# The last experts stage of a four-layer network as one stream over its chunks of tokens

## The diff under test

The general stage is replaced by one of its own for these experts. TensorE makes the hidden tiles of the next chunk's first expert ahead of the last expert's output matmuls. The sum, the gates and the turned gates have two buffers each. The sum begins with the first expert's weighted result. The gates are turned after the fifth expert of their own chunk; the bias term is one matmul with the turned gates into the bank in which the four sums are then turned by matmuls with the identity, which add to it. This total of a chunk is made after the second expert of the next chunk, and VectorE adds it to `x` ahead of its fourth expert. Each chunk of `x` goes out in a DMA of its own once it is stored. The loop's body holds two chunks, with the first and the last chunk outside it.

```diff
-def add_to_x(core):
...
-def wide_experts(core):
...
+def wide_expert_stage(core, out):
+    nc, w, ps, const = core.nc, core.pack(7), core.ps, core.const
+    NE, DEPTH = 8, 4
+    PER = NE * DEPTH
+    OUT, SUM, GTURN = 2, 4, 5
+    gates = core.gate(NE)
+    with stage_scope(nc) as ctx:
+        sb = lambda n, shape: ctx.enter_context(nc.sbuf_tensor(f"experts4_{n}", shape, F32))
+        sem = lambda n: nc.alloc_semaphore("experts4_" + n)
+        hs = sb("hidden", [P, 2 * DEPTH, CHUNK])
+        acc = sb("acc", [P, 2, 4, P])
+        g = sb("gate", [P, 2, 4, NE])
+        gt = sb("gate_turned", [P, 2, CHUNK])
+        s = {n: sem(n) for n in ["set", "g_ready", "gt_done", "gt_ready", "h_done", "h_ready", "y_done", "y_added",
+                                 "sum_done", "stored", "sent"]}
+        block = ctx.enter_context(nc.Block())
+        def chunks(eng, one):
+            one(0, 0, True, False)
+            with eng.Fori(0, NCHUNK // 2 - 1) as i:
+                one(i * 2 + 1, 1, False, False)
+                one(i * 2 + 2, 0, False, False)
+            one(NCHUNK - 1, 1, False, True)
+        @block.sync
+        def _(sp):
+            for c in range(NCHUNK):
+                cols = slice(c * CHUNK, (c + 1) * CHUNK)
+                sp.wait_ge(s["stored"], c + 1)
+                sp.dma_start(out[:, cols], core.x[:, cols]).then_inc(s["sent"], 16)
+            sp.wait_ge(s["sent"], 16 * NCHUNK)
+        @block.gpsimd
+        def _(pool):
+            pool.memset(gt[:, :, :], 0.0).then_inc(s["set"], 1)
+            def one(c, p, first, last):
+                past(pool, s["y_added"], (c - 1) * NE)
+                past(pool, s["gt_done"], c - 1)
+                pool.tensor_copy(g[:, p, :, :], gates[:, bass.ds(c * 4, 4), :]).then_inc(s["g_ready"], 1)
+            chunks(pool, one)
+        @block.tensor
+        def _(pe):
+            wait_pack(pe, core, 7)
+            def hidden(c, e):
+                for f in range(DEPTH):
+                    past(pe, s["h_ready"], c * PER + (e * DEPTH + f - 1))
+                    pe.matmul(ps[:, f % 2, :], w("W1", (e * DEPTH + f) * P, P), core.a[:, tok(c * CHUNK, CHUNK)],
+                              start=True, stop=True).then_inc(s["h_done"], 1)
+            def output(c, e):
+                past(pe, s["y_added"], c * NE + (e - 1))
+                pe.wait_ge(s["h_ready"], c * PER + (e + 1) * DEPTH)
+                for t in range(4):
+                    for f in range(DEPTH):
+                        last = pe.matmul(ps[:, OUT + e % 2, t * P:(t + 1) * P],
+                                         hs[:, e % 2 * DEPTH + f, t * P:(t + 1) * P],
+                                         w("W2", (e * DEPTH + f) * P, P), start=(f == 0), stop=(f == DEPTH - 1))
+                last.then_inc(s["y_done"], 1)
+            def gates_turn(c, p):
+                pe.wait_ge(s["g_ready"], c + 1)
+                past(pe, s["gt_ready"], c)
+                for t in range(4):
+                    last = pe.transpose(ps[0:NE, GTURN, t * P:(t + 1) * P], g[:, p, t, :], const("ident"))
+                last.then_inc(s["gt_done"], 1)
+            def total(c, p):
+                pe.wait_ge(s["y_added"], c * NE + NE)
+                pe.wait_ge(s["gt_ready"], c + 1)
+                past(pe, s["stored"], c)
+                pe.matmul(ps[:, SUM, :], w("b2"), gt[:, p, :], start=True, stop=False, skip_group_check=True)
+                for t in range(4):
+                    last = pe.matmul(ps[:, SUM, t * P:(t + 1) * P], acc[:, p, t, :], const("ident"), start=False,
+                                     stop=True, skip_group_check=True)
+                last.then_inc(s["sum_done"], 1)
+            def one(c, p, first, last):
+                for e in range(NE):
+                    if e + 1 < NE:
+                        hidden(c, e + 1)
+                    elif not last:
+                        hidden(c + 1, 0)
+                    output(c, e)
+                    if e == 1 and not first:
+                        total(c - 1, 1 - p)
+                    if e == 4:
+                        gates_turn(c, p)
+                if last:
+                    total(c, p)
+            hidden(0, 0)
+            chunks(pe, one)
+        @block.scalar
+        def _(act):
+            wait_pack(act, core, 7)
+            act.wait_ge(s["set"], 1)
+            def one(c, p, first, last):
+                for e in range(NE):
+                    past(act, s["y_done"], c * NE + (e - 1))
+                    for f in range(DEPTH):
+                        j = e * DEPTH + f
+                        act.wait_ge(s["h_done"], c * PER + (j + 1))
+                        act.activation(hs[:, e % 2 * DEPTH + f, :], ps[:, f % 2, :], ACT.Gelu,
+                                       bias=w("b1", j, 1)).then_inc(s["h_ready"], 1)
+                    if e == 5:
+                        act.wait_ge(s["gt_done"], c + 1)
+                        past(act, s["sum_done"], c - 1)
+                        act.activation(gt[0:NE, p, :], ps[0:NE, GTURN, :], ACT.Copy).then_inc(s["gt_ready"], 1)
+            chunks(act, one)
+        @block.vector
+        def _(dve):
+            def add(c, p, e):
+                dve.wait_ge(s["y_done"], c * NE + (e + 1))
+                past(dve, s["y_added"], c * NE + e)
+                for t in range(4):
+                    y, gate = ps[:, OUT + e % 2, t * P:(t + 1) * P], g[:, p, t, e:e + 1]
+                    if e == 0:
+                        last = dve.tensor_scalar(acc[:, p, t, :], y, gate, None, ALU.mult)
+                    else:
+                        last = dve.scalar_tensor_tensor(out=acc[:, p, t, :], in0=y, scalar=gate, in1=acc[:, p, t, :],
+                                                        op0=ALU.mult, op1=ALU.add)
+                last.then_inc(s["y_added"], 1)
+            def store(c):
+                dve.wait_ge(s["sum_done"], c + 1)
+                xs = core.x[:, tok(c * CHUNK, CHUNK)]
+                dve.tensor_tensor(xs, ps[:, SUM, :], xs, ALU.add).then_inc(s["stored"], 1)
+            def one(c, p, first, last):
+                dve.wait_ge(s["g_ready"], c + 1)
+                past(dve, s["sum_done"], c - 1)
+                for e in range(NE):
+                    if e == 3 and not first:
+                        store(c - 1)
+                    add(c, p, e)
+                if last:
+                    store(c)
+            chunks(dve, one)
...
-def layer3_ffn(core):
-    w = core.pack(7)
+def layer3_ffn(core, out):
     extra, gate_fn, act_fn, pe_first = cosine_gates(core)
     router_stage(core, "route4", 7, core.a, 8, lambda b: b["comp"][:, :], gate_fn, core.gate(8), extra=extra,
                  act_fn=act_fn, pe_first=pe_first)
-    expert_stage(core, "experts4", 7, 8, core.gate(8), wide_experts(core),
-                 lambda e, f, lo, n: w("W2", (e * 4 + f) * P, P), 4, lambda e: (4 * e, 0, P), b2=w("b2", rows=8),
-                 finish=add_to_x(core), n_hidden=32)
+    wide_expert_stage(core, out)
 def program(nc, dram, out):
...
             (6, lambda: attention_stage(core, "attn3", NB, 4, 16, plain_attention(core, 6),
                                         next_load=lambda sp: load_pack(sp, core, dram, 7))),
             (7, lambda: layer3_cond2(core)),
-            (7, lambda: layer3_ffn(core)),
+            (7, lambda: layer3_ffn(core, out)),
         ]
         for _, run in stages:
             run()
-        with ExitStack() as end:
-            stored = end.enter_context(nc.semaphore("stored"))
-            block = end.enter_context(nc.Block())
-
-            @block.sync
-            def _(sp):
-                sp.dma_start(out, core.x[:, :]).then_inc(stored, 16)
-                sp.wait_ge(stored, 16)
 def host_layout(i):
```

## The computation

```python
comb = jnp.sum(jax.nn.one_hot(top_i, E, dtype=x.dtype) * gate_probs[..., None], axis=-2)
h = jax.nn.gelu(jnp.einsum('bsd,edf->ebsf', x, W1) + b1[:, None, None, :], approximate=False)
eo = jnp.einsum('ebsf,efd->ebsd', h, W2) + b2[:, None, None, :]
out = jnp.einsum('ebsd,bse->bsd', eo, comb)
...
x = x + _L3_ffn_ref(_L3_cond2_ref(...), ...)
return x
```

## Baseline

| what | before |
| --- | --- |
| time, median of 3 runs | 4672.22 us (4669.35 to 4680.54) |
| the profiled execution's own time | 4662.41 us |
| span of the profile | 4660.6 us |
| PE busy over the span | 4309.6 us (92%) |
| DVE, ACT, POOL busy | 54%, 40%, 16% |
| mean granted clock of TensorE | 0.959 |
| this stage | from about 4123 us to the last add at 4653.2 us |

### Profiler output for the unedited kernel

How to read it: one execution, slowest core, us unless ns; L and a number is a source line. 1 busy time by engine, 2 the same in 40 slices (tenths; PEclk the granted TensorE clock), 3 DMA queues, 4 the chain that set the end, 5 groups by cost and what they waited for, 6 DMA issues and landing times. The chain is left out here.

```text
span 4660.6 us, 118083 instructions
## 1 busy us (share of the span) xinstructions
PE 4309.6 (92%) x41087; PEld 3214.5 (69%) x41087; DVE 2494.8 (54%) x7506; ACT 1859.3 (40%) x4669; POOL 761.1 (16%) x3314
## 2 busy tenths in 40 slices
PE   6999999999998999998799999999997887889998
PEld 4556777777876888886355787787875555566666
DVE  5775664555554777776555444666666563421111
ACT  4433443333331444444233222666664452333333
POOL 1111220000001555554122000111111210000000
PEclk9999999999998999998699998999998997989999
DMA  1000000000000000000000000000000100000000
GB/s 53 0 0 25 0 0 25 0 0 0 0 0 10 1 2 1 1 1 1 33 1 0 3 0 0 3 3 3 3 3 2 52 0 1 0 1 0 0 0 18
DMA packets 3080, 28.73 MB, mean 6 GB/s; under 512 B 320, under 2 KB 832, under 8 KB 1216
## 3 DMA queue, kind: packets, MB, share of 16 engines
q1 hardware_dynamic: 2768, 24.81, 1.4%
HBM read 22.71 MB, written 2.10 MB: 5 GB/s over the span
## 5 line engine op out<-in xcount | busy, mean ns | idle before, releaser
L2231 DVE SCALAR_TENSOR_TENSOR experts_acc<-banks,experts_gate,experts_acc 128x128 f32<-128x128 f32 x512 | 144.2, 345 | 461.7 <-PE banks L2177 460.6
L2177 PEld LDWEIGHTS banks<-weights,experts_hidden 128*128 128x128 f32 x2560 | 303.3, 192 | 55.0 <-issue 49.7
L604 DVE TENSOR_REDUCE cells_row_max<-banks 128x4 f32<-128x512 f32 x384 | 238.5, 684 | 161.6 <-PE banks L397 161.6
L2177 PE MATMUL banks<-weights,experts_hidden 128*128 128x128 f32 x2560 | 305.2, 275 | 0.0
L761 PE MATMUL banks<-clock_fill 128*128 128x512 bf16 x932 | 284.8, 394 | 7.4 <-DVE wave_bias_parts L1612 7.4
L2450 ACT ACTIVATE experts_hidden<-banks,weights 128x512 f32<-128x512 f32 x256 | 175.8, 687 | 268.5 <-PE banks L2447 265.2
L1412 PEld LDWEIGHTS banks<-act_a,weights 128*128 128x128 f32 x2032 | 256.1, 196 | 25.6 <-DVE act_a L1670 18.0
L2447 PE MATMUL banks<-act_a,weights 128*128 (+1 forms) x512 | 262.3, 643 | 0.7 <-ACT experts_hidden L2450 0.3
L1412 PE MATMUL banks<-act_a,weights 128*128 (+1 forms) x2032 | 248.7, 281 | 10.8 <-DVE act_a L1670 10.7
L541 ACT ACTIVATE cells_probs<-banks 128x512 f32<-128x512 f32 x384 | 198.2, 603 | 95.0 <-PE banks L437 90.0
L604 DVE TENSOR_REDUCE attn_row_max<-banks 128x4 f32<-128x512 f32 x256 | 159.0, 684 | 134.8 <-PE banks L397 134.8
(11 more groups left out here) (522 smaller groups left out, 9904.5 us busy)
## 6 DMA issues: line engine op xcount, KB each, us to landing
weights<-in_p SPq DMA_DIRECT2D x1, 2894.5 KB, 17.2
weights<-in_p SPq DMA_DIRECT2D x1, 2894.0 KB, 9.2
weights<-in_p SPq DMA_DIRECT2D x2, 1364.0 KB, 7.1
x_res<-in_x SPq DMA_DIRECT2D x1, 2048.0 KB, 14.9
out_x<-x_res SPq DMA_DIRECT2D x1, 2048.0 KB, 6.3
weights<-in_p SPq DMA_DIRECT2D x1, 1836.0 KB, 10.9
weights<-in_p SPq DMA_DIRECT2D x1, 1835.5 KB, 6.9
weights<-in_p SPq DMA_DIRECT2D x1, 1344.5 KB, 9.8
```

Of the source, the lines that this page charges most:

```text
L604: dve.tensor_reduce(mt[:, 4 * g:4 * g + 4], bank, AX_X, ALU.max).then_inc(s["max_ready"], 1)
L2177: last = pe.matmul(ps[:, 2 + e % 2, t * P:(t + 1) * P], hs[lo:lo + n, (tile + f) % slots, t * P:(t + 1) * P], out_rhs(e, f, lo, n), start= ...
L2231: last = dve.scalar_tensor_tensor(out=acc[:, t, :], in0=ps[:, 2 + e % 2, t * P:(t + 1) * P], scalar=g[:, t, e:e + 1], in1=acc[:, t, :], op ...
```

## A guess before measuring

TensorE was taken to bound the stage, with the loss at chunk boundaries: 5 us saved per chunk, 35 us over seven, plus 3 us at the first chunk and 2 us at the end, 40 us in all; 4631 us, range 4621 to 4644.

## On the chip

| what | before | after |
| --- | --- | --- |
| time, median of 4 runs each | 4673.1 us (4669.35 to 4680.54) | 4618.58 us (4615.91 to 4622.08) |
| the profiled execution's own time | 4662.41 us | 4622.08 us |
| start of the router's last gate operation | 4121.16 us | 4131.40 us |
| from there to the end of the span (the stage) | 539.4 us | 488.9 us |
| from chunk to chunk | 66.15 us (mean of seven steps, last add to last add) | 59.75 us (total to total) |

The account below looks back on a forecast made before the run.

Parts of the forecast that it names:

- What bounds the stage: Inside a chunk TensorE runs without a gap at full clock; the missing 8 us per chunk lie at the boundary.
- Waits and clock as two parts of the loss: At the boundary, dependent steps follow one another, then the first sixteen hidden passes run at a lower clock, 0.76.
- the chunk's remaining cost: TensorE's own work per chunk after the change: 58.2 + 2.5 = 60.7 us, 0.5 us more if a wait shows.
- The gate turn: Four gate transposes that stay in each chunk, at most 1.03 us.
- bias matmul: Stays in each chunk, as wide as a hidden one: 3.70/4 = 0.93 us.
- turn of the sums: Eight short passes that stay in each chunk: 8 of 32 in 3.57 us, 0.89 us.
- The hidden tiles of an expert: Hidden matmuls inside a chunk, 3.70 us per expert; with 3.57 us of output matmuls, eight experts cost 58.2 us.
- The 0.5 us of allowance: Added to each chunk's 60.7 us if a loop's turn or a late buffer shows.
- The first chunk: At the stage's start, the opening gate turn and bias part go away: 3 us saved.
- The end: Only the last eighth's store follows the last add, 2 to 3 us against 6.3 us; 2 us net saved.
- Slower, by a stream that keeps a lowered clock: In this stage, 0.86 clock throughout turns 485 us into 564 us, the kernel about 4710 us; slower's chance 0.02.

## Review

### Why the prediction had the way right and the size too small

The forecast was 4631 us, 40 us less; 4618.58 us was measured, 54.5 us less (47 to 63), below the low end of the range of 4621 to 4644 us. The stage itself, counted from the router's last gate operation, which both kernels share, to the end of the span, went from 539.4 to 488.9 us: 50.5 us less. A boundary is the place where one chunk of 512 tokens ends and the next begins.

**The main cause** is the order of work at the boundary between chunks. Before, TensorE waited there for the last add, for the store, and for the turned gates, and its clock then fell. One boundary of before, TensorE's first three groups of matmuls after the last add with the idle time ahead of each, 1.22, 0.98 and 0.68 us:

```profile
4320.65 0.66 PE L2184 MATMUL banks<-constants,experts_acc 128*128 128x128 f32 x4 [1.22 <-DVE experts_acc L2231]
4322.29 0.60 PE L2156 MATMUL banks<-constants,experts_gate 128*8 128x128 f32 x4 [0.98 <-DVE x_res L2247]
4323.56 1.89 PE L2161 MATMUL banks<-weights,experts_gate_turned 8*128 8x128 f32 x8 [0.68 <-ACT experts_gate_turned L2201]
```

With that order put back into the changed kernel, and all else left as changed, 35.1 of the 50.5 us that the stage had given came back, and chunks stood 63.5 us apart where the clock held and 66.3 to 66.6 us where it fell, against 59.75 us after the change and 66.15 us before.

The other 15.4 us: with the old order put back the clock fell at three boundaries only, where before it fell at all seven, and chunks were 64.71 us apart on the mean, which makes 10.1 us; the end, with a store per chunk, was 4.1 us shorter than before, and the first chunk 1.2 us. The new buffers and the other form of bias and turn have little direct worth per chunk: at a clock of 1.00 the old order took 63.84 us per chunk in the kernel before and 63.5 us in the changed one. Why the clock fell less often there is not shown.

**What bounds the stage**: said to be TensorE inside a chunk, with 8 us lost at each boundary. Right. The changed kernel's chunk is 8 x (3.62 + 3.57) + 0.86 + 0.89 + 0.44 = 59.71 us of TensorE's own work, out of the 59.75 measured, and from 4143 to 4610 us it is busy for all of the 467 us.

**Waits and clock as two parts of the loss**: named in the forecast, not priced apart. The runs price them. With the old order put back and the clock still at 1.00 a chunk took 63.5 us, so the waits and the passes around them cost 3.75 us. A fall of the clock cost 2.8 us more there. Bf16 matmuls that nothing reads, put into the waits of the kernel before, held its clock at 1.00 and brought chunks from 66.15 to 63.84 us: 2.3 us, by an independent way. The two parts, 3.75 and 2.3 to 2.8 us, come to 6.05 to 6.55 us, against the 6.4 us that a chunk gained (66.15 to 59.75). The Trainium skill, "TensorE: Matmul & The Clock Gate", under "HAM oscillation — how this bites in real kernels", tells of a kernel whose clock falls again in every turn of its loop because the array waits for a DMA, and advises a loop order in which it stays busy. This trace agrees on the cost and the cure, with 0.76 granted over a boundary before and 1.00 after; here the waits are three short ones for other engines, the longest 1.22 us. They brought the lower clock at all seven boundaries before, and at three of seven with the old order put back.

**The step that failed is the chunk's remaining cost.** The forecast put it at 60.7 us and added 0.5 us for a loop's turn or a late buffer; it came to 59.75 us. Seven steps of 1.45 us make some 10 of the 10.5 us by which the stage's gain was too small. Three terms did it. (1) The gate turn was taken at "at most 1.03 us" from the stage's first chunk, a row that ran at a granted clock of 0.50; after the change it took 0.44 us. The sum does not follow its own terms here: 1.03 + 0.93 + 0.89 us for gate turn, bias matmul and turn of the sums is 2.85 us, and 2.5 was used without a reason; the three came to 2.19, so 0.3 us was lost there, and by the terms as listed it would have been 0.7. (2) The hidden tiles of an expert were taken at 3.70 us, as in seven of the eight chunks before; after the change most took 3.62 us, eight times per chunk: 0.64 us. Why is open. (3) The 0.5 us of allowance for a loop's turn or a late buffer: no such wait shows, TensorE was busy for all of the 20.7 us of a window over a boundary.

**The first chunk**: 3 us forecast. From the last gate operation to the first chunk's last add it was 66.3 us before and 67.0 us after, but the latter holds 3.6 us of the second chunk's tiles: 3.0 us saved. The number is right, in part by luck. The opening gate turn and bias part gave more, as TensorE's first hidden tile starts 1.45 us after the gate operation and not 5.6; some 1.2 us went back, 0.4 us on the first eight tiles, which now wait for a table load of ScalarE (1.28 us in the chain), 0.4 us on the gate turn inside the chunk, and the rest on hidden tiles of 3.68 us.

**The end**: 2 us net forecast, 3.3 us measured (10.1 against 6.8 us from the start of the last add to the end of the span). The bias matmul ahead of the last store took 1.12 us, and the 256 KB store landed in 2.0 us, the low end of the estimate.

**The tiles made ahead**, which the change names first, carry almost nothing: without them the stage took 490.1 us in place of 488.9. Once the total (bias matmul and turn of the sums) and the gate turn are away from the boundary, TensorE has eight hidden tiles to make there, with or without a head start; they cost only 0.19 us more in a row. The forecast did not tell the parts apart. With the total alone put back to its chunk's end the stage took 498.5 us, 9.6 us more, a wait of 1.22 us per boundary at a clock of 1.00. With the whole order put back it was 35.1 us more; the 25.5 us between the two belong to the other two waits and the falls of the clock together, and were not taken apart.

**Slower, by a stream that keeps a lowered clock** (chance 0.02): did not come; the granted clock from 4143 to 4610 us is 1.00.

Not settled: some 4 us between the stage's 50.5 us and the medians' 54.5 us. With 50.5 us less the kernel would have taken about 4622 us, just inside the range, so the mis-sized chunk alone would not have left it; these 4 us came on top. They lie inside the interval of 47 to 63 us, and the part ahead of the stage, the same in all kernels, ended anywhere from 4119.3 to 4131.4 us in the six profiles, a spread wider than the 4 us.

### What to carry to other kernels

Price what is left after an overlap by rows taken from the steady stream, at full clock, and not from the first chunk or from a boundary. Here that mends the gate turn alone: the 3.70 us of the tiles did come from the steady stream, and the 3.62 us stood in the first chunk. Where TensorE waits at each turn of a loop, look for two costs, the waits and the lower clock behind them: a few matmuls that nothing reads, put into the waits, measure the second without a change of order (2.3 us per chunk here). Move the dependent tail of a chunk (add, turn, store) into the middle of the next one; work made ahead gave only 1.2 us here, where the engine had other work at that point anyway.

### What was not expected of the hardware

The clock does not answer alike to like boundaries. With the old order put back, seven boundaries had the same passes and nearly the same idle times, 1.2, 0.8 to 1.0 and 0.7 us, and the clock fell at three of them, the third, the fifth and the seventh. One where it fell, in windows from the start of the last add (the first wait is over before the fall):

```profile
core 0: us, PE busy (x) PEld busy (x) DVE busy (x) ACT busy (x) POOL busy (x), PEclk, DMA share, GB/s
...
4317.50:4319.90 2.40, 1.16 (x8) 0.97 (x8) 1.10 (x4) 0.00 (x0) 0.21 (x1) 1.00 0.00 0
4319.90:4321.70 1.80, 1.00 (x4) 0.35 (x4) 0.69 (x1) 0.00 (x0) 0.00 (x0) 0.69 0.11 42
4321.70:4324.50 2.80, 2.12 (x4) 1.08 (x4) 0.00 (x0) 0.59 (x1) 0.00 (x0) 0.50 0.18 67
4324.50:4327.00 2.50, 2.50 (x4) 0.83 (x4) 0.00 (x0) 0.69 (x1) 0.00 (x0) 0.50 0.00 0
4327.00:4330.00 3.00, 3.00 (x8) 1.03 (x6) 0.00 (x0) 1.72 (x3) 0.00 (x0) 0.93 0.00 0
```

It fell to the lower level, 0.50 of full speed, during the second wait, and was back at 1.00 soon after 4327 us, with TensorE busy since 4322.4 us. The boundary ahead of it and the one behind it show 1.00 throughout.

The hidden tiles of an expert took one of two times, 3.62 or about 3.69 us, with the same matmuls: before, 3.62 us in the first chunk and 3.70 us in the loop; after, 3.68 us in the first and last chunk and 3.62 us in the loop. In the slower ones ScalarE's first Gelu starts some 0.07 us later after its matmul. Why was not tried.
